# A cross-attention and mixture-of-experts kernel: x transposed in 32x32 blocks by VectorE, a wide up product, the down product one tile later

## The diff under test

- TensorE no longer transposes x. The rows come in four quarters of 256 features, quarter a on partitions 32a to 32a+31, and one VectorE transpose of 128x1024 in 32x32 blocks lays them out; the high and low parts are then read from it in SBUF. The rows of the gate and up weights are loaded in the matching order, each in four DMAs of 32 partitions.
- For the shared tiles the quarters come by four plain DMAs from SyncE. For the expert tiles GpSimd issues four indirect gathers of 128 pieces (1 KB each) where it issued one of 128 rows (4 KB each), from a table of piece numbers that it writes once. The shared rows are added to the output by a plain accumulating DMA.
- The up product is one of 512 columns; the hidden tile is transposed, split and multiplied as one 128x512.
- TensorE works gate of tile t, hidden transposes of tile t-1, up of tile t, down of tile t-1. Each weight buffer has its own counters, and the down weights are split one tile later than the others.

```diff
+            def in_quarters(c, rows):
+                for a in range(QN):
+                    sp.dma_start(chunk(c, I)[32 * a:32 * a + 32], rows[a * QW:(a + 1) * QW, :].rearrange("(k p) n -> p k n", p=32)).then_inc(s_raw[c], 16)
+
...
+            def shared_rows(it, n, half, first=False):
+
+                if not first:
+                    sp.wait_ge(s_xlo, it * 4 + (2 * n - 2))
+                rows = tokens[bass.ds(it * (2 * P) + (n * P - half * T), P), :].rearrange("(g r) f -> r g f", r=32)
+                for a in range(QN):
+                    sp.dma_start(x_in[n][32 * a:32 * a + 32, :].rearrange("p (g f) -> p g f", g=P // 32),
+                                 rows[:, :, a * QW:(a + 1) * QW]).then_inc(s_rows[n], 16)
+
...
+            def load_rows(t, n):
+                pool.dma_start(idx_s[n][:], slot_tiles[:, bass.ds(t, 1), :].rearrange("p t two -> p (t two)")).then_inc(s_idx_s[n], 16)
+
+            def load_gather(t, n):
+                pool.dma_start(idx_g[n][:], gather_slots[:, bass.ds(t * QN, QN)]).then_inc(s_idx_g[n], 16)
+
+            pieces = tokens.rearrange("t (a f) -> (t a) f", a=QN)
 
             def gather(n):
-                pool.indirect_dma_start(out=row_in_t[n], out_offset=None, in_=tokens[:, :],
-                                        in_offset=bass.IndirectOffsetOnAxis(ap=idx_g[n][:, 0:1].bitcast(U32), axis=0)).then_inc(s_gath[n], 16)
-
-            def fetch_rows(it, n):
-
-                pool.wait_ge(s_idx_g[n], it * 16 + 32)
-                pool.wait_ge(s_xT, it * 4 + (2 * n + 2))
+                for g in range(P // 32):
+                    pool.indirect_dma_start(out=x_in[n][:, g * QW:(g + 1) * QW], out_offset=None, in_=pieces[:, :],
+                                            in_offset=bass.IndirectOffsetOnAxis(ap=idx_g[n][:, g:g + 1].bitcast(U32), axis=0)).then_inc(s_gath[n], 16)
+
+            def add_shared(it, n, half, first=False):
+
+                if n == 0 and not first:
+                    pool.wait_ge(s_add[1], it * 16)
+                elif n == 1:
+                    pool.wait_ge(s_add[0], it * 16 + 16)
+                pool.wait_ge(s_y, it * 4 + (2 * n + 2))
                 pool.sem_inc(s_passed)
-                gather(n)
-
-            def add_rows(it, n):
-
-                pool.wait_ge(s_y, it * 4 + (2 * n + 2))
+                pool.dma_start(out[bass.ds(it * (2 * P) + (n * P - half * T), P), :], row_out_t[n], accum_op=ALU.add).then_inc(s_add[n], 16)
...
+            def routed_step(m, n, first=False):
+
+                t = m * 2 + (SHT + n)
+                pool.wait_ge(s_idx_g[1 - n], m * 16 + (32 + 16 * n))
+                pool.wait_ge(s_xlo, t * 2 + 4)
+                pool.sem_inc(s_passed)
+                gather(1 - n)
+                pool.wait_ge(s_gath[n], m * 64 + 128)
+                pool.sem_inc(s_passed)
+                load_gather(t + 4, n)
                 if n == 0:
-                    after(pool, s_add[1], it * 16)
+                    pool.wait_ge(s_add[1], m * 16 + 16 * SPAIRS)
                 else:
-                    pool.wait_ge(s_add[0], it * 16 + 16)
+                    pool.wait_ge(s_add[0], m * 16 + (16 * SPAIRS + 16))
+                pool.sem_inc(s_passed)
+                if not first:
+                    load_rows(t + 1, 1 - n)
+                pool.wait_ge(s_y, t * 2 + 2)
                 pool.sem_inc(s_passed)
                 pool.indirect_dma_start(out=out[:, :], out_offset=bass.IndirectOffsetOnAxis(ap=idx_s[n][:, 0:1].bitcast(U32), axis=0),
                                         in_=row_out_t[n], in_offset=None, compute_op=ALU.add).then_inc(s_add[n], 16)
...
+            def gathered_hi(t, n):
+
+                act.wait_ge(s_xT, t + 1)
                 for c in range(2):
-                    act.wait_ge(s_xT, k * 2 + (c + 1))
-                    act.activation(xT_hi[:, 4 * c:4 * c + 4, :], v3(bank[c][:], 4, P), ACT.Copy).then_inc(s_xhi, 1)
+                    act.activation(blocks(xT_hi.rearrange("p k n -> p (k n)"))[:, 4 * c:4 * c + 4], quarters(x_in[n])[:, 4 * c:4 * c + 4], ACT.Copy).then_inc(s_xhi, 1)
...
+            def hidden_hi(t):
+
+                act.wait_ge(s_hT, t + 1)
+                after(act, s_down, t * 2)
+                act.activation(hT_hi[:], v3(bank[5][:], IB, P), ACT.Copy).then_inc(s_hhi, 1)
+
+            def rows_out(t, it, n, shared):
+
+                act.wait_ge(s_down, t * 2 + 1)
+                if not shared:
+                    act.wait_ge(s_idx_s[n], it * 16 - (SPAIRS * 16 - 16))
+                after(act, s_add[n], it * 16)
                 for c in range(2):
                     act.wait_ge(s_down, t * 2 + (c + 1))
-                    if c == 0:
-                        act.wait_ge(s_idx_s[n], it * 16 + 16)
-                        if n == 0:
-                            act.wait_ge(s_add[0], it * 16)
-                        else:
-                            act.wait_ge(s_add[1], it * 16)
                     act.activation(row_out_t[n][:, c * 512:(c + 1) * 512], bank[6 + c][:], ACT.Copy,
-                                   scale=idx_s[n][:, 1:2].bitcast(F32)).then_inc(s_y, 1)
-
-            with act.Fori(0, SHT // 2) as it:
+                                   scale=1.0 if shared else idx_s[n][:, 1:2].bitcast(F32)).then_inc(s_y, 1)
+
+            def next_set(c, raw_count):
+                if not isinstance(raw_count, tuple):
+                    if raw_count:
+                        split_hi(c, raw_count)
+                else:
+                    last, set_no = raw_count
+                    with act.If(last > 0):
+                        split_hi(c, set_no + 2)
+
+            def tile(it, n, shared, first=False, last=0, ended=0):
+                t = it * 2 + n
+                if not shared:
+                    last = (act.value_load(tile_row[0:1, 1, bass.ds(t, 1)], min_val=0, max_val=1),
+                            act.value_load(tile_row[0:1, 0, bass.ds(t, 1)], min_val=0, max_val=NE - 1))
+                    if not first:
+                        ended = (act.value_load(tile_row[0:1, 1, bass.ds(t - 1, 1)], min_val=0, max_val=1),
+                                 act.value_load(tile_row[0:1, 0, bass.ds(t - 1, 1)], min_val=0, max_val=NE - 1))
+                act.wait_ge(s_gate, t + 1)
+                after(act, s_h, t)
+                act.activation(silu[:], bank[2][:], ACT.Silu).then_inc(s_silu, 1)
+                if not first:
+                    hidden_hi(t - 1)
+                next_set(0, last)
+                act.wait_ge(s_up, t + 1)
+                gathered_hi(t + 1, 1 - n)
+                next_set(1, last)
+                if not first:
+                    if n == 0:
+                        rows_out(t - 1, it - 1, 1, shared)
+                    else:
+                        rows_out(t - 1, it, 0, shared)
+                    next_set(2, ended)
...
-            v.wait_ge(s_const, 18)
+            v.wait_ge(s_const, 16)
             phase_a(v, dve_step)
 
 
-            def gathered_lo(k):
+            def rows_T(it, n, shared):
+
+                if shared:
+                    v.wait_ge(s_rows[n], it * (16 * QN) + 16 * QN)
+                else:
+                    v.wait_ge(s_gath[n], it * (16 * QN) - (SPAIRS - 1) * (16 * QN))
+                v.transpose(x_in[n], x_in[n]).then_inc(s_xT, 1)
+
+            def gathered_lo(t, n):
                 for c in range(2):
-                    v.wait_ge(s_xhi, k * 2 + (c + 1))
-                    v.tensor_tensor(xT_lo[:, 4 * c:4 * c + 4, :], v3(bank[c][:], 4, P),
-                                    xT_hi[:, 4 * c:4 * c + 4, :].bitcast(F32), ALU.subtract).then_inc(s_xlo, 1)
-
-            def tile(it, n):
+                    v.wait_ge(s_xhi, t * 2 + (c + 1))
+                    v.tensor_tensor(blocks(xT_lo.rearrange("p k n -> p (k n)"))[:, 4 * c:4 * c + 4], quarters(x_in[n])[:, 4 * c:4 * c + 4],
+                                    blocks(xT_hi.rearrange("p k n -> p (k n)"))[:, 4 * c:4 * c + 4].bitcast(F32), ALU.subtract).then_inc(s_xlo, 1)
+
+            def hidden_lo(t):
+
+                v.wait_ge(s_hhi, t + 1)
+                v.tensor_tensor(hT_lo[:], v3(bank[5][:], IB, P), hT_hi[:].bitcast(F32), ALU.subtract).then_inc(s_hlo, 1)
+
+            def next_set(c, done):
+                if not isinstance(done, tuple):
+                    if done:
+                        split_lo(c, range(PARTS), done)
+                else:
+                    last, set_no = done
+                    with v.If(last > 0):
+                        split_lo(c, range(PARTS), set_no * PARTS + PARTS)
+
+            def tile(it, n, shared=True, first=False, last=0, ended=0, next_shared=True):
                 t = it * 2 + n
-                early = isinstance(t, int)
-                if not early:
-                    last = v.value_load(tile_row[0:1, 1, bass.ds(t, 1)], min_val=0, max_val=1)
-                    set_no = v.value_load(tile_row[0:1, 0, bass.ds(t, 1)], min_val=0, max_val=NE - 1)
-
```

(235 more changed lines are left out.)

243 lines of the change are left out of this document (114 added, 129 removed).

## The program it belongs to

```python
x = x + _L0_xattn_ref(_layernorm(x, axis=-1), ctx_2048)      # quantize, then einsum
x = x + _L0_ffn_ref(_layernorm(x, axis=-1), ...)
# in _L0_ffn_ref, with x now the layer-normed tokens:
scores = sigmoid(x @ router_w)                               # top 8 of 32 in the best 4 of 8 groups
xs = jnp.repeat(x, K, axis=0)[sort_idx]                      # rows sorted by expert
gate = ragged_dot(xs, w_gate, group_sizes)
up = ragged_dot(xs, w_up, group_sizes)
down = ragged_dot(silu(gate) * up, w_down, group_sizes)
routed = (down[unsort].reshape(T, K, H) * tkw[..., None]).sum(axis=1)
shared = silu(x @ sw_gate) * (x @ sw_up) @ sw_down
return routed + shared
```

## Where the time went without the edit

| what | before |
|---|---|
| time, median of 3 runs | 7014.79 us (7010.69 to 7015.33) |
| the profiled execution's own time, its span | 7012.1 us, 7010.6 us |
| TensorE matmul busy | 6579.1 us, 94% of the span |
| TensorE weight load busy | 5842.1 us, 83% |
| VectorE busy | 2198.5 us, 31% |
| ScalarE busy | 2048.6 us, 29% |
| GpSimd busy | 1913.1 us, 27% |
| chain of waits that ended last | TensorE 87%, VectorE 5%, issue 5% |
| granted TensorE clock, mean; from 1400 us on | 0.977; 1.00 |
| tiles (scatter-adds in the table of groups) | 334 |
| indirect gather of 128 rows on GpSimd, one | 1.00 us |
| indirect scatter-add on GpSimd, one mean | 1.81 us |

### Its profile

How to read it: one execution, slowest core, us unless ns; L and a number is a source line. 1 busy time by engine, 2 the same in 40 slices (tenths; PEclk the granted TensorE clock), 3 DMA queues, 4 the chain that set the end, 5 groups by cost and what they waited for, 6 DMA issues and landing times.

```text
span 7010.6 us, 112716 instructions
## 1 busy us (share of the span) xinstructions
PE 6579.1 (94%) x38899; PEld 5842.1 (83%) x38901; DVE 2198.5 (31%) x4146; ACT 2048.6 (29%) x3839; POOL 1913.1 (27%) x1906
## 2 busy tenths in 40 slices
PE   0666799999999999999999999999999999999999
PEld 0455678888888888888888888888888888888888
DVE  2777863521112222123231222132232323233121
ACT  2444432232222222223232233232232323233221
POOL 1433322266632222222222222222222222222222
PEclk9877899999999999999999999999999999999999
DMA  1222242233223333334343334343343435344222
GB/s 57 72 73 72 78 141 57 54 78 79 57 60 93 96 93 84 69 95 129 96 129 60 93 96 129 60 129 93 95 129 95 132 75 149 93 132 129 59 58 57
DMA packets 234984, 635.55 MB, mean 91 GB/s; under 512 B 45422, under 2 KB 45424, under 8 KB 234928
## 3 DMA queue, kind: packets, MB, share of 16 engines
q0 software_dynamic: 135856, 387.30, 26.0%
q1 hardware_dynamic: 99072, 247.62, 9.8%
HBM read 424.46 MB, written 210.34 MB: 91 GB/s over the span
## 4 chain that ended last, share of the span: by engine, by line
PE 87%; DVE 5%; issue 5%; ACT 1%; POOL 1%; DVEq 0%; DMA 0%; POOLq 0%; ACTq 0%
PE bank L1023 27%; PE bank L1025 27%; PE bank L1024 27%; PE bank L1018 4%; PE bank L1107 2%; DVE w_raw L656 1%; ACT w_hi L503 1%; DVE w_lo L674 1%; PE bank L1047 0%; DVE w_raw L742 0%; DVE amax L737 0%; DVE row_out L754 0%; DVE xT_lo L760 0%; POOL w_raw L365 0%; DVE w_raw L736 0%
## 5 line engine op out<-in xcount | busy, mean ns | idle before, releaser
L1023 PE MATMUL bank<-w_hi,xT_hi 128*128 128x256 f32 (+1 forms) x8528 | 2808.5, 329 | 170.5 <-DVE xT_lo L760 158.9
L1024 PE MATMUL bank<-w_lo,xT_hi 128*128 128x256 f32 (+1 forms) x8528 | 2771.3, 325 | 0.0
L1025 PE MATMUL bank<-w_hi,xT_lo 128*128 128x256 f32 (+1 forms) x8528 | 2770.5, 325 | 0.0
L1023 PEld LDWEIGHTS bank<-w_hi,xT_hi 128*128 128x128 f32 x8528 | 1634.4, 192 | 318.5 <-DVE xT_lo L760 110.0
L1024 PEld LDWEIGHTS bank<-w_lo,xT_hi 128*128 128x128 f32 x8528 | 1636.4, 192 | 139.7
L1025 PEld LDWEIGHTS bank<-w_hi,xT_lo 128*128 128x128 f32 x8528 | 1633.2, 192 | 130.7
L412 POOL DMA_INDIRECT out_dram<-row_out,idx_s x334 | 604.6, 1810 | 2463.1 <-ACT row_out L610 2324.8
L800 DVE TENSOR_TENSOR hid<-bank,silu 128x256 f32<-128x256 f32 x668 | 280.3, 420 | 2965.4 <-PE bank L1025 2965.2
L1023 PE MATMUL bank<-w_hi,hT_hi 128*128 128x512 f32 x2672 | 1072.5, 401 | 0.0
L1025 PE MATMUL bank<-w_hi,hT_lo 128*128 128x512 f32 x2672 | 1044.5, 391 | 0.0
L1024 PE MATMUL bank<-w_lo,hT_hi 128*128 128x512 f32 x2672 | 1040.9, 390 | 0.0
(11 more groups left out here) (173 smaller groups left out, 4159.6 us busy)
## 6 DMA issues: line engine op xcount, KB each, us to landing
w_raw<-in_L_ffn_w_gate_dram SPq DMA_DIRECT2D x32, 2048.0 KB, 9.2
w_raw<-in_L_ffn_w_up_dram SPq DMA_DIRECT2D x32, 2048.0 KB, 12.2
w_raw<-in_L_ffn_w_down_dram SPq DMA_DIRECT2D x32, 2048.0 KB, 13.4
tokens<-scr POOLq DMA_DIRECT2D x33, 512.0 KB, 5.5
w_raw<-in_ctx_dram SPq DMA_DIRECT2D x32, 512.0 KB, 5.0
w_raw<-in_x_dram SPq DMA_DIRECT2D x32, 512.0 KB, 3.7
out_dram<-row_out POOLq DMA_DIRECT2D x32, 512.0 KB, 3.1
idx_g<-slots POOLq DMA_DIRECT2D x337, 1.0 KB, 3.5
```

The lines of the kernel that those rows point to most:

```text
L1023: pe.matmul(dst, xs[0], ws[0], start=first, stop=False)
L1024: pe.matmul(dst, xs[0], ws[1], start=False, stop=False)
L1025: return pe.matmul(dst, xs[1], ws[0], start=False, stop=last)
```

## On the chip

The edit saved 5.3% of the run time.

| what | before | after |
|---|---|---|
| median (lowest to highest, 4 runs each) | 7012.74 us (7009.82 to 7015.33) | 6640.17 us (6637.83 to 6644.13) |
| ratio, 95% interval | | 0.9469 (0.9453 to 0.9486) |
| span of the profiled execution | 7010.6 us | 6638.4 us |
| TensorE matmul busy | 6579.1 us | 6197.4 us |
| TensorE matmuls and transposes in the trace | 38899 | 28203 |

A forecast was written before the change was run, and what follows sets the result against it. TensorE was taken to bound the kernel from the first shared tile on; 1.2 us less a tile over 334 tiles is 400 us, and expert ends add 15: 7015 - 400 + 15 gives 6630 us, range 6585 to 6695.

The forecast's parts named there:

- TensorE bounds the kernel, so what leaves it leaves the time: From the first shared tile on: TensorE is always busy, 17.96 us a tile; removed work shortens the time unless a new wait appears.
- The three terms: Savings on TensorE in each tile: x transposes, wider up product, one run of hidden transposes; together 1.2 us, 400 us over 334 tiles.
- The transposes of x: Eight transposes on TensorE in each tile, claimed to hold it for 0.88 us, which would leave the time.
- the wide up product: Up product in each tile: 24 matmuls of 512 columns for 48 of 256, 5.45 us for 5.76, 0.3 us less.
- the run of four hidden transposes: Hidden transposes on TensorE in each tile: two pairs become one run of four, saving one entry, near 0.05 us.
- Up to 1 us lost at each of the 32 expert ends, 15 us in the sum: Where an expert ends, differences, transpose and hidden product must precede the next gate product: up to 1 us lost, 15 us in all.
- The count: Work that must end before the next gate product at an expert's end: 16.4 us of a 16.75 us tile.
- The first phase and the tail stay: The parts before and after the run of tiles were claimed to keep their times, with no change in the sum.
- GpSimd's four gathers fit in the tile: Four gathers for one on GpSimd, 4 us, claimed to fit in the tile beside one scatter-add.
- the strongest way to a slower kernel: Gathers and scatter-add on one GpSimd queue take 20 us a tile; 270 expert tiles lose 2 us each: 7480 us; slower 0.04.
- The VectorE transpose: Transpose of 128x1024 added to VectorE, estimated at 1.2 us and hidden in an ordinary tile.

## Review

### Why the prediction was right, and where its sum was off

**TensorE bounds the kernel, so what leaves it leaves the time: right.** The main cause of the 372.6 us is that a tile holds TensorE for 16.79 us where it held it for 17.98 us, 1.19 us in each of 334 tiles, 397 us. Two additions to the changed kernel showed it as work and not as waits. Eight transposes that nobody waits for, put back on TensorE, cost 297 us (6937.66 us), and the up product put back alone into halves of 256 columns cost 107 us (6747.19 us).

**The three terms: two right, the smallest came to nothing.** The transposes of x were put at 0.88 us a tile (0.89 by the 297 us over 334 tiles, 0.91 by the trace of that run), the wide up product at 0.3 us (0.32 by the 107 us, 0.30 by the trace), the run of four hidden transposes at 0.05 us. That last term doesn't show: with the up product in halves a tile took 17.09 us, so the transposes of x and the single run together took 0.89 us from the 17.98, which the transposes alone account for. So the period was put at 16.75 us and is 16.79 us, 13 us in all. The 0.3 us of the up product is what the spacing gives: 48 matmuls of 256 columns, 0.12 us each, for 24 of 512 columns, 0.227 us each. The Trainium skill, "TensorE: Matmul & The Clock Gate", section "Back-to-back issue gap", has N / 2.4 ns plus 2.5 ns between isolated matmuls at the high clock, 109 ns for 256 columns and 216 for 512; an estimate from these figures is 2.5 ns saved for each pair of halves, 0.06 us a tile. The traces have 120 and 227 ns, so 13 ns a pair and 0.31 us a tile, and the measured 0.30 to 0.32 us decides.

**What the prediction did not say: the later down product is the condition of the gain.** It counted the removed work against a TensorE that never waits, which held only for the order as changed. With the old order, taking the eight transposes out of the kernel before gave 39 us instead of 294 (6983.09 against 7021.85 us): from the last up matmul to the first down matmul it still took 1.03 us instead of 1.14, since TensorE now waited there for VectorE's half of the hidden product. With the new order, VectorE transposing x and the up product still in halves, the kernel took 6747.19 us, 275 us less than the kernel before. And the changed kernel with the down product put back behind its own up product took 7975.68 us, 1335 us more than the changed one and 954 us more than the kernel before, since each tile then waits 2.57 us for VectorE's hidden product and for its split by ScalarE and VectorE, and in more than half of the tiles (195 of 333) the down product behind that runs partly at half clock. Not all of this is the order's price in the kernel before, which hid part of that chain by working the hidden tile in two halves. The new order by itself, with the transposes and the narrow up product left in, was not run; adding their prices to the changed kernel (6640 + 297 + 107) gives an estimate of 7044 us, no faster than the kernel before.

**Up to 1 us lost at each of the 32 expert ends, 15 us in the sum: wrong, nothing is lost there.** TensorE has no wait between 2092 and 6607 us. At the end of the expert near 4000 us the last x difference ends at 4003.92, 1.27 us before the next gate product starts at 4005.19. The count had put the end at 16.4 us of the tile; it is at 15.5 us. ScalarE makes the four high parts in 3.89 us and VectorE the four differences in 4.63 us, overlapping, and the high part of x started 0.03 us after the VectorE transpose had ended. That the forecast came within 10 us is partly luck: the 15 us that it added for these ends did not come, and about 24 us that it left out did.

**"The first phase and the tail stay": the second half of this failed.** The first gate product starts at 979.50 us, where it started at 978.72, and from the start of the last matmul to the end of the span it is 15.4 us, where it was 15.7. But work that is shifted by one tile must be drained wherever the run of tiles is cut, and the changed kernel cuts it twice: between the shared and the expert tiles, and at the end. In each place the down product has nothing ahead of it that hides the hidden product, its transposes and its split. The waits are 10.8 us at the change and 6.6 us at the end; behind them the two down products and one gate product run partly at half clock and take 2.8, 2.4 and 1.7 us more. That is 24.3 us, nearly all of the 25 us between 397 us and the 372 us of the two spans. The first tiles have no part in it: the wait of 2.05 us there has one of 1.68 us in the kernel before. The drains cost more than the bare chain, for which TensorE waited 0.85 + 1.55 = 2.4 us in a tile of the kernel with the down product put back. At the change VectorE first waited 5.03 us for the gathered rows of the next tile and transposed them (2059.10) before it made the hidden product (2060.27), and ScalarE split four parts of the next weights (2061.50, 3.88 us) before it made the high part of the hidden tile (2066.24). At the end TensorE and ScalarE stood 2.81 and 4.93 us without a wait that the profile shows; what held them there stays open. This ledger is read from the trace of the changed kernel; no kernel without the first cut was run, and none with another order of ScalarE's and VectorE's work at it.

**GpSimd's four gathers fit in the tile: right.** They take 4 x 1.01 us, the scatter-add 1.66 us, and TensorE has no wait at all between 2100 and 6600 us, for a gather or for anything else; the strongest way to a slower kernel, a GpSimd step of 20 us, did not come up. The VectorE transpose was put at 1.2 us and takes 1.235 us. The Trainium skill, "VectorE: DVE Perf Modes", section "The three transpose paths", says that it works in 32x32 blocks only. The kernel makes that enough by its layout in four quarters, paid for by DMAs and by the order of the weight rows: the change replaces 0.88 us of the engine that bounds by 1.235 us of one that is busy for 38% of the span. The loads of the shared rows by SyncE moved no time of their own that the traces show, since TensorE was busy for 599.7 and is busy for 600 of the 600 us from 1400 to 2000 us.

### What to carry to other kernels

When one engine is full in every tile, price a change by the distance between its starts, and then look at what each removed piece stood in front of: here eight transposes covered the wait for the hidden product, and taking them out alone gave back 39 of 294 us. Shift the dependent product by one tile first; then, as here, removed work counts in full. Such a shift has to be drained at each place where the loop is cut, so count the cuts, and price each with the whole chain, with what stands ahead of the chain on the other engines, and with the clock behind it.

### What the runs showed of the hardware

Short waits that come in every tile can cost TensorE half as much again, most of it through its clock: with the down product behind its own up product TensorE waited 859 us for the hidden product and its split, and the kernel took 1335 us more. In the tile near 4010 us of that kernel TensorE waited 0.85 us, did four transposes, waited 1.55 us, and the next 3.2 us were granted 0.50 (1.2 GHz, matmuls of 512 columns 0.43 us apart instead of 0.227). That cost 1.66 us, more than the second wait itself. It is not the same in every tile: 138 of 333 down products took 5.6 us, near the 5.45 us at full clock, and 195 took 6.9 us or more, behind waits of the same length; what decides between them stays open. The mean clock over the span fell to 0.929, from 0.973. By contrast the single wait of 0.56 us in each tile of the kernel without its x transposes left the clock at 1.00 (windows from 1400 us on). The Trainium skill, "TensorE: Matmul & The Clock Gate", section "Back-to-back issue gap", has a gap of N / 1.2 ns at the low clock, from which an estimate for 512 columns is 427 ns; the 0.43 us of the traces agree.
